# Second attention: value products in two halves, and each tile's output copied by ScalarE

**Trace summary.** The page is one execution under the profiler, slowest core; times in us unless marked ns, Lnnn a source line. Parts: engine busy times, 40 slices in busy tenths (PEclk is TensorE's granted clock), DMA queues, the critical chain, the costliest instruction groups (busy, mean ns, idle before and its releaser), DMA issues.

```text
span 2099.1 us, 31619 instructions
## 1 busy us (share of the span) xinstructions
PE 1835.7 (87%) x10000; PEld 982.3 (47%) x10000; DVE 1496.1 (71%) x2654; ACT 1334.5 (64%) x1780; POOL 115.0 (5%) x143
## 2 busy tenths in 40 slices
PE   3999989999995999799979888888888888886998
PEld 2777733333334777677745222222222222224776
DVE  6888851200007888988878989789989987855887
ACT  1777735898892777645533767667777765684554
POOL 6000000000005000210000000000000000004000
PEclk9899985999996999889975999789999986897999
DMA  5000000000001000000000000000000000000000
GB/s 133 1 1 0 1 10 1 1 1 1 1 1 60 1 0 0 0 1 0 0 0 1 2 2 1 1 1 2 1 2 2 1 1 1 1 2 0 6 5 10
DMA packets 20455, 13.64 MB, mean 6 GB/s; under 512 B 6464, under 2 KB 17440, under 8 KB 20352
## 3 DMA queue, kind: packets, MB, share of 16 engines
q1 hardware_dynamic: 20352, 12.22, 2.1%
HBM read 10.90 MB, written 1.31 MB: 6 GB/s over the span
## 4 chain that ended last, share of the span: by engine, by line
PE 73%; DVE 18%; issue 4%; ACT 3%; DVEq 1%; DMA 1%; SPq 0%; ACTq 0%
PE PS L497 18%; PE PS L331 15%; PE PS L349 13%; PE PS L572 12%; DVE PM L1040 9%; PE PS L484 6%; DVE XN L823 3%; PE PS L398 2%; PE PS L488 1%; PE PS L338 1%; ACT SCR L764 1%; PE PS L420 1%; PE PS L309 1%; DVE ST L798 1%; PE PS L293 1%
## 5 line engine op out<-in xcount | busy, mean ns | idle before, releaser
L1040 DVE TENSOR_REDUCE PM<-PS 128x1 f32<-128x512 f32 x1024 | 638.5, 684 | 97.2 <-PE PS L572 90.0
L773 ACT ACTIVATE SCR<-PS 128x1024 f32<-128x1024 f32 x512 | 518.6, 1023 | 241.4 <-PE PS L484 241.4
L572 PE MATMUL PS<-STK,STK 32*128 32x512 f32 x1024 | 387.1, 535 | 98.1 <-DVE PM L1040 88.1
L497 PE MATMUL PS<-SCR,VA 128*32 128x512 f32 (+1 forms) x3328 | 453.2, 619 | 10.0 <-DVE OS L992 9.7
L484 PE MATMUL PS<-STK,STK 32*128 32x512 f32 (+1 forms) x1664 | 407.4, 506 | 9.2 <-ACT SCR L773 3.6
L331 PE MATMUL PS<-XS,WS 128*128 (+1 forms) x1536 | 398.8, 407 | 12.3 <-ACT XN L713 9.9
L572 PEld LDWEIGHTS PS<-STK,STK 32*128 32x128 f32 x1024 | 159.9, 199 | 447.4 <-DVE PM L1040 405.2
L699 ACT CAST HS<-XN 128x512 fp32r<-128x512 f32 x384 | 235.9, 618 | 180.9 <-DVE XN L898 180.9
L331 PEld LDWEIGHTS PS<-XS,WS 128*128 128x128 f32 x1536 | 297.9, 196 | 89.6 <-issue 16.9
L764 ACT ACTIVATE SCR<-PS 128x1024 f32<-128x1024 f32 (+3 forms) x320 | 262.1, 937 | 58.6 <-PE PS L488 44.1
L349 PE MATMUL PS<-HS,WS 128*128 128x512 f32 x1152 | 284.2, 391 | 7.4 <-DVE HS L902 7.4
(11 more groups left out here) (130 smaller groups left out, 939.5 us busy)
## 6 DMA issues: line engine op xcount, KB each, us to landing
W<-in_L_ffn_w SPq DMA_DIRECT2D x16, 256.0 KB, 5.4
W<-in_L_ffn_W SPq DMA_DIRECT2D x8, 256.0 KB, 3.9
W<-in_L_ffn_W SPq DMA_DIRECT2D x8, 128.0 KB, 4.0
out<-X SPq DMA_DIRECT2D x4, 256.0 KB, 2.3
WA<-in_wa SPq DMA_DIRECT2D x2, 256.0 KB, 3.5
XN<-in_headspread SPq DMA_DIRECT2D x1, 512.0 KB, 3.4
STK<-max_rows SPq DMA_DIRECT2D x32, 8.0 KB
CON<-in_sel SPq DMA_DIRECT2D x1, 384.0 KB, 6.0
```

What stands on the lines that cost most here:

```text
L497: ins = pe.matmul(PS[j * VW:j * VW + m, 4, c0:QT], values_flat[:, at:at + m], prob[:, buf, j, 0:QT - c0], start=first, stop=last, skip_gro ...
L572: pe.matmul(PS[:, 5 + turn % 3, :], STK[0][j, hg, q0:q0 + P], STK[1][j, hg, i * QT:(i + 1) * QT], start=True, stop=True).then_inc(q["mps"], 1)
L773: nc.scalar.activation(prob[:, k % 2, 2 * part:2 * part + 2, :], PS[:, 2 * part:2 * part + 2, :], ACT.Exp, scale=SCALE1).then_inc(q["ex"], 1)
L1040: v.tensor_reduce(PM[:, (k % HG) * BPT + quarter, i:i + 1], PS[:, 5 + turn[1] % 3, :], AX_X, ALU.max).then_inc(q["mused"], 1)
```

**Old kernel.**

- time, median of three: 2112.2 us
- the profiled execution: 2100.94 us, its span 2099.1 us
- TensorE (PE) busy: 1835.7 us, 87% of the span
- VectorE (DVE) busy: 1496.1 us, 71%
- ScalarE (ACT) busy: 1334.5 us, 64%
- mean granted TensorE clock: 0.916
- row maxima, L1040, on VectorE: 1024 times, mean 684 ns
- exponentials, L773, on ScalarE: 512 times, mean 1023 ns
- units for the maxima, L572, on TensorE: 1024 times, mean 535 ns
- chain that ended last: TensorE 73%, VectorE 18% of the span

**Reference program.**

```python
def _L1_attn_ref(x, head_mask, qkv_w, qkv_b, fc_w, fc_b):
    N, S, D = x.shape
    H, hd = (NUM_HEADS, HEAD_DIM)          # 16 heads of 8 features
    qkv = jnp.einsum('nsd,ed->nse', x, qkv_w) + qkv_b
    qkv = qkv.reshape(N, S, H, 3, hd).transpose(3, 0, 2, 1, 4)
    q, k, v = (qkv[0], qkv[1], qkv[2])
    ...
    energy = jnp.einsum('nhqd,nhkd->nhqk', q, k)
    attention = jax.nn.softmax(energy / jnp.sqrt(jnp.float32(hd)), axis=-1)
    out = jnp.einsum('nhqk,nhkd->nhqd', attention, v)
    out = out.transpose(0, 2, 1, 3).reshape(N, S, H * hd)
    out = jnp.einsum('nsd,ed->nse', out, fc_w) + fc_b
    return out
...
x = x + _L1_attn_ref(_layernorm(x, axis=-1), L1_attn_head_mask, L1_attn_qkv_w, L1_attn_qkv_b, L1_attn_fc_w, L1_attn_fc_b)
```

**Modification.** In the second attention each step's value products are made in two halves of 256 queries: the first after two of the units, the second at the end of the step. The second part of the next scores moves behind the first half. The four units visit the row groups in the order 2, 3, 0, 1. ScalarE's exponentials are a written-out loop instead of one on the engine, and ScalarE copies bank 4, after the second exponential of the next tile's first step; VectorE copied it before.

```diff
+        ORDER = (2, 3, 0, 1)
...
+            def half_values(hg, buf, kb, half):
+                c0 = half * QT // 2
+                for j in range(HG):
+                    at = (kb * H + hg * HG + j) * (HD + 1)
+                    m = min(VW, NB * H * (HD + 1) - at)
+                    ins = pe.matmul(PS[j * VW:j * VW + m, 4, c0:c0 + QT // 2], values_flat[:, at:at + m],
+                                    prob[:, buf, j, c0:c0 + QT // 2], start=(kb == 0 and half == 0), stop=(kb == NB - 1),
+                                    skip_group_check=True)
+                return ins
...
                     def unit(i):
                         if units:
-                            max_unit(t + i + (1 if turning and i >= turn_at else 0), target, quarter, i, k % NQ)
+                            max_unit(t + i + (1 if turning and i >= turn_at else 0), target, quarter, ORDER[i], k % NQ)
...
                     ahead(0)
                     unit(0)
                     unit(1)
-                    ahead(1)
                     if k == 0 and n > 0:
                         pe.wait_ge(q["oev"], n)
                     pe.wait_ge(q["ex"], 2 * NB * n + 2 * k + 2)
-                    values(L, n // NQ, k % 2, k, 0, k == 0, k == NB - 1)
+                    half_values(n // NQ, k % 2, k, 0)
                     if turning:
                         max_turn(t + turn_at, n + 1)
+                    ahead(1)
                     unit(2)
                     unit(3)
+                    half_values(n // NQ, k % 2, k, 1).then_inc(q["pv"], 1)
...
+            def evacuate(tiles):
+
+                q = s["attn1"]
+                act.wait_ge(q["pv"], tiles * NB)
+                if tiles > 1:
+                    act.wait_ge(q["res"], tiles - 1)
+                nc.scalar.copy(OS[:, :], PS[:, 4, :]).then_inc(q["oev"], 1)
...
-                    with act.Fori(0, NHG) as hg:
-                        done = hold(act, hg * (2 * NB * NQ), 2 * NB * NT1)
-                        for k in range(NB * NQ):
-                            for part in range(2):
-                                act.wait_ge(q["qk"], done + (2 * k + part + 1))
-                                nc.scalar.activation(prob[:, k % 2, 2 * part:2 * part + 2, :],
-                                                     PS[:, 2 * part:2 * part + 2, :], ACT.Exp, scale=SCALE1).then_inc(q["ex"], 1)
+                    for k in range(NB * NT1):
+                        for part in range(2):
+                            act.wait_ge(q["qk"], 2 * k + part + 1)
+                            nc.scalar.activation(prob[:, k % 2, 2 * part:2 * part + 2, :],
+                                                 PS[:, 2 * part:2 * part + 2, :], ACT.Exp, scale=SCALE1).then_inc(q["ex"], 1)
+                            if k % NB == 0 and part == 1 and k > 0:
+                                evacuate(k // NB)
+                    evacuate(NT1)
...
                     for k in ks:
-                        if k == 0 and (not isinstance(n, int) or n > 0):
-                            evacuate(L, n - 1, n * NB)
...
-                evacuate(L, NT1 - 1, NT1 * NB)
+                v.wait_ge(q["mused"], t + 3)
                 turned((0, t), NT1 - 1)
```

More of the change, by code:

```diff
@@ L490, in scores, with values @@
                 ins.then_inc(s[L]["qk"], 1)
-            def values(L, hg, buf, kb, c0, first, last):
+            def values(hg, buf, kb, c0, first, last):
                 for j in range(HG):
@@ L498, in values @@
                                     start=first, stop=last, skip_group_check=True)
-                ins.then_inc(s[L]["pv"], 1)
+                return ins
[7 more added lines that the diff above has]
+                                    skip_group_check=True)
+                return ins
             def attn0():
@@ L548, in attn0 @@
                         pe.wait_ge(q["oev"], n)
-                    values(L, hg, i % 3, kb, max(0, j) * P, kb == 0, j == BPT - 1)
+                    values(hg, i % 3, kb, max(0, j) * P, kb == 0, j == BPT - 1).then_inc(q["pv"], 1)
                     if kb == TURN_STEP and n > 0:
@@ L1076, in span @@
                             if units(k):
-                                max_unit((base, t), k // HG + 1 if k < MAX_STEP else 0, i, k % NQ)
+                                max_unit((base, t), k // HG + 1 if k < MAX_STEP else 0, ORDER[i], k % NQ)
                                 t += 1
```

**Outcome.** The kernel now needs 4.4% less time.

The changed kernel takes 1999.51 us, median of ten runs (1995.42 to 2024.66), against 2112.07 us for the kernel before, also ten runs (2075.25 to 2159.05). The ratio is 0.956, with a 95% interval from 0.949 to 0.963. The kernel before spreads over 84 us and the changed one over 29; the ratio is taken without the slow runs of the kernel before, so it stands for about 92 us, while the medians of all runs are 112.6 us apart. The profiled executions differ by 103.0 us of span (2099.1 and 1996.1 us).

A forecast was written before the change was run, and what follows sets the result against it. VectorE's maxima were taken to wait each step for units behind TensorE's value-product block. Steps -59, low clock +5, copy -10 with half taken back, last tile +5: together -54 us, so 2057 us, 8 in 10 between 2025 and 2088.

The forecast's parts named there:

- What bounds the step: Second attention's loop: VectorE idles some 0.3 us of each 2.72 us step, its next unit stuck behind the value-product block.
- A half at 0.5 us: TensorE's value products in the second attention: half a block should take about 0.5 us, estimated from 1.0 us for 512 columns.
- the danger that a half costs 0.75 us: Strongest way to slower: weights loaded twice and fixed costs make TensorE's step about 2.9 us and the limit, about 2160 us.
- 0.25 us gained in each of 236 steps: Second attention's steps with units, about 236: each gains 0.25 us from the cut block, -59 us.
- The low-clock stretches kept, +5 us: Some 24 of the steps run at clock 0.50, where TensorE sets the pace; they gain little, +5 us.
- more such stretches: Risk to the size of the gain: doubled low-clock stretches would give back some 35 us.
- The copy, 5 us net: Copy leaves VectorE, 0.68 us in 15 tiles, -10 us; half taken back as ScalarE's copy delays each tile's first value products.
- The last tile, +5 us: Last tile of the second attention: no maxima, and its second scores wait behind a half block, +5 us.
- The order of the row groups: Second attention's units: the new order lets them run beside the scores issued with them; no separate size given.

**Why the prediction was wrong: it priced the steps too low and left the clock as it was.**

The forecast was 2057 us (its terms give 2058), between 2025 and 2088; the kernel takes 1999.5. The direction and the mechanism of the steps were right, and the sum was too small by half: 54 us of gain forecast, 112.6 us between the medians. What it missed most is TensorE's clock.

**The main cause.** Cutting the block of value products in two lets VectorE's row maxima, which bound the stage, run without a pause. With the cut alone undone, and everything else of the change kept, a tile took 45.9 or 46.3 us as in the kernel before; with it, 40.7 or 41.2. With the copy put back on VectorE and the loop back on the engine, so that only the cut, the move of the scores and the order were left, the kernel took 2001.5 us, 107 us less than the median of the kernel before on that chip and 74 us less than its quickest run. The cut alone, with the scores and the order as before, was not run. The step fell from 2.72 to 2.39 us because the gap on TensorE between two pairs of units fell from 1.0 to 0.57 us, and three PSUM banks hide the shorter one. Of the 103.0 us between the two profiles 70.9 are this and the shorter tile boundary, and 32.1 are TensorE's clock.

**What bounds the step: right.** The prediction said that VectorE waits each step for a unit stuck behind the block. Its idle time ahead of the maxima fell from 25.2 to 5.1 us in 300 us of the trace.

**A half at 0.5 us: right, a little low.** It keeps TensorE for 0.57 us, and the danger that a half costs 0.75 us did not come.

**0.25 us gained in each of 236 steps: mis-sized.** The rows gave 2.72 - 4 x 0.60, a little over 0.3 us, and the prediction took 0.07 us off without a reason from the profile. VectorE reached its full pace, 0.60 us a maximum, and the step gained 0.33 us. Sixteen steps make 5.3 us and the copy 0.5, but a tile gained 5.1 us: 0.7 us are given back, perhaps by what VectorE does once a tile (the division, the last reduction of the maxima), which could use its pauses before; this last reading is argued, not shown. Thirteen tiles at 5.1 us, 5.0 us ahead of the first copy, and 1.9 us in the tile with maxima in only 12 of its steps are 74 us, where the prediction had 59 for the steps and 5 for the copy, 64.

**The low-clock stretches kept, +5 us: the step that failed.** The prediction took the two dozen steps at 1.2 GHz as fixed, lost 5 us of gain in them, and thought only of more such stretches. They went away: 32.1 us in the pair of profiles. In the kernel before, all three falls start within 3 us of the copy of bank 4, where TensorE waits 0.7 us for VectorE. In a slower kernel, with VectorE's copy kept and ScalarE's loop written out, it was all five falls after 1200 us. Moving that copy to ScalarE and writing ScalarE's loop out, in an otherwise unchanged kernel, gave 2068.7 us instead of 2108.5 and removed the falls at the boundaries; writing the loop out without moving the copy gave 2135.3 beside 2122.3 us and kept them. Cutting the block, with the scores moved and reordered but the copy left on VectorE, removed them too, with the wait still in place. So at the boundaries between tiles with maxima a fall needed both, the wait and the idle time of every step, and either half of the change cures it. Longer waits did it elsewhere: with one block in the changed kernel, TensorE waited 1.59 us and then 1.11 us in the last tile, and the clock fell for 65 us. The fastest of the ten runs of the kernel before, 2075 us, is 76 us above the changed kernel, a little more than the 70.9 us that the tiles give; the other runs probably had low stretches on top.

The Trainium skill, TensorE: Matmul & The Clock Gate, Part 1, says that the throttled state is the default and that "activity releases the throttle". The three falls at boundaries, where TensorE waits, agree with it. The same part has the gate set by how busy the engine has been. By the busy share of the profile one run doesn't fit: with the old row order in the changed kernel TensorE was busy 40.00 of 40 us and stayed at 0.50. That share also counts the time in which a matmul queues behind another on its row groups, so it is no measure of the work done.

**The copy, 5 us net: right in size.** ScalarE's copy takes 0.58 us and makes the tile 0.5 us shorter in the changed kernel, some 7 us (they are in the 5.1 us a tile above), and 0.8 us shorter in the kernel before. Between whole executions less of it shows: the changed kernel's median is 2.0 us below that with VectorE's copy, though the two were not measured together. Its larger worth in the kernel before was the clock.

**The last tile, +5 us: right in sign.** It takes 35.0 us instead of 32.2, 2.7 us more.

**The order of the row groups: said in one clause, and of greater weight.** The prediction said that the new order lets units run beside the scores. It keeps what the kernel before already had. Either part without the other clashes: the old order in the changed kernel gave 2447.3 us, and the new order in the kernel before 2283.5 us, both mostly through the clock, which stayed at 0.50 in the one and lay there for half of the stage in the other.

With these sizes in its sum the prediction would have read 2112 - 74 - 32 + 3 = 2009 us. The profiled run of the kernel before took 2100.94 us, 11 us less than the median, so its 32 us of low clock are probably less than a usual run loses; that would cover the 9 us still missing to 1999.5.

**What to carry to other kernels.**

When a long block on an in-order engine starves a consumer that works through a few banks, compare the block with the slack of the banks (banks times the consumer's pace, less the time from a bank's release to its next use), and cut it until it fits: here the slack was 0.5 us by the rows, a gap of 1.0 us starved the consumer and one of 0.57 us didn't (the rows put the slack a little low), and it then ran at its own pace, so price such a change at the whole of the consumer's idle time. Look at the granted clock of the stage before you change it: a short wait in a stage where TensorE already idles in each step can cost tens of microseconds by way of the clock, and a change that fills the idle time gets that back too. When matmuls on parts of the array are moved past each other, check which row groups now stand side by side. And a table load moved onto the first step is a wait as well: here it took TensorE's wait at the first step from 1.2 to 2.5 us.

**What the runs showed of the hardware.**

- TensorE's clock doesn't follow the busy share that the profile shows. With the old row order it was busy 40.00 of 40 us at 0.50, from 1180 to 2180 us, and the clock didn't rise; the changed kernel, busy 19 to 20 of 20 us in its tiles with maxima, stayed at 1.00. The two differ in which row groups stand beside each other, and matmuls that queue on one count as busy. A half started every 2.16 us at 0.50 instead of 1.20. What exactly the clock is set by stays open.
- The Trainium skill, TensorEngine Tiling (Array Packing), Key Properties, says that different tiles "can execute LdWeights and Matmul in parallel". The trace agrees: scores and units on four row groups start within 0.01 us (1402.69 and 1402.70) and the two scores take 0.49 us. With two units on the scores' own row groups the two scores took 0.72 us.
- The kernel before has no fixed time: ten runs lie between 2075 and 2159 us with the same instructions, and in seven more runs the mean granted clock goes with the time, 0.931 in one of 2075 us and 0.886 in one of 2145.
- The clock fell after short waits. In the kernel before it was 0.7 us once a tile, with 0.4 us of idle time in each step besides, and it fell after three of fourteen such waits. With one block instead of two halves in the changed kernel it was 1.59 and 1.11 us in the last tile, which then ran at 0.50 and took 58.7 us instead of 35.0. After a wait of 2.5 us at the first step, for a table load, it fell in three of five profiles.
